# Class-token steps behind the strips, weights centred a step sooner, bias split ahead of the retention

## The edit

The class token's first three steps on TensorE go from strip steps 2, 4, 5 to 7, 9, 11, and its last three from retention steps 0, 1, 2 to 3, 4, 5; they use other PSUM banks. Its second normalisation goes from the end of the strips to retention steps 1 and 2 on VectorE. VectorE subtracts the weight means at strip step 1 instead of 2. The bias split goes ahead of the first rotation. Waits follow.

```diff
-        cls_bank = ps[:, 2, :]
+        cls_bank, cls_rest = ps[:, 3, :], ps[:, 4, 256:512]
-        CLS_STEPS = (2, 4, 5)
+        CLS_STEPS = (NG, NG + 2, NG + 4)
# GpSimd
-            cls_root(19)
-
             for k in range(STEPS):
...
+                if k == 1:
+                    cls_root(19)
# ScalarE, retention
-                if k == 1:
+                if k == 4:
                     act.wait_ge(s_setup, 24)
+                    act.wait_ge(s_state, 2 * k + 1)
                     for h in range(NH):
-                        last = nc.scalar.activation(ccol[:, 2 + h:3 + h], cls_bank[:, 4 + h:5 + h],
+                        last = nc.scalar.activation(ccol[:, 2 + h:3 + h], cls_rest[:, 4 + h:5 + h],
# VectorE, strips
-                if k == 2:
+                if k == 1:
                     dve.wait_ge(s_wmean, 1)
                     nc.vector.tensor_tensor(wproj[:, :], wall[:, PROJ:PROJ + 3 * D], weight_means,
                                             ALU.subtract).then_inc(s_wproj, 1)
...
-            cls_norm(14, ch2, cxn2)
-            cls_scale(14, cxn2)
# VectorE, retention
+            split_bias()
             for k in range(NSLOT + 6):
                 if k < NSLOT:
                     rotate(k)
                 if k == 0:
-                    split_bias()
                     nc.vector.tensor_copy(tri_b[:, :], const("tri"))
-                if k in (0, 2):
-                    class_token(3 + k)
+                if k == 0:
+                    class_token(2)
+                if k == 1:
+                    cls_norm(14, ch2, cxn2)
+                if k == 2:
+                    cls_scale(14, cxn2)
                 if 0 <= k - 2 < NSLOT:
                     mask_scores(k - 2)
+                if k == 3:
+                    class_token(3)
+                if k == 4:
+                    setup(24)
+                if k == 5:
+                    class_token(5)
# TensorE, class_token
                 if step == 0:
                     pe.wait_ge(s_wproj, 1)
                     pe.wait_ge(s_setup, 7)
+                    pe.wait_ge(s_strd, NG - 1)
# TensorE, strips: turn of strip g
-                    if g == 1:
-                        pe.wait_ge(s_setup, 14)
# TensorE, project(0)
-                    pe.wait_ge(s_setup, 14)
# TensorE, keys_values
+                if t == 4:
+                    pe.wait_ge(s_setup, 25)
# TensorE, from_state
-                if t == 0:
-                    pe.wait_ge(s_setup, 27)
# TensorE, retention
-                if k < 3:
-                    class_token(3 + k)
+                if 3 <= k < 6:
+                    class_token(k)
```

More of the change, by code:

```diff
@@ L689, in class_token @@
                     setup(8)
-                    nc.vector.tensor_copy(ccol[0:64, 0:1], pa[0:64, 0, 0:1]).then_inc(s_setup, 1)
+                    nc.vector.tensor_copy(ccol[0:64, 0:1], cls_bank[0:64, 0:1]).then_inc(s_setup, 1)
                 if step == 1:
@@ L693, in class_token @@
                     nc.vector.tensor_copy(cqkv.rearrange("p (a e j) -> p e a j", a=3, e=2),
-                                          pa[0:1, 0, 0:192].rearrange("p (e a j) -> p e a j", a=3, e=2)).then_inc(s_setup, 1)
+                                          cls_bank[0:1, 0:192].rearrange("p (e a j) -> p e a j", a=3, e=2)).then_inc(s_setup, 1)
                     setup(11)
@@ L700, in class_token @@
                     setup(13)
-                    nc.vector.tensor_scalar(P[:, PRING - 1, :], pa[:, 0, 256:320], GAMMA ** -256.0, None, ALU.mult).then_inc(s_state, 1)
+                    nc.vector.tensor_scalar(P[:, PRING - 1, :], cls_bank[:, 256:320], GAMMA ** -256.0, None, ALU.mult).then_inc(s_state, 1)
                     nc.vector.scalar_tensor_tensor(ch2, cv, cst1[:, 4:5], crow, ALU.mult, ALU.add).then_inc(s_setup, 1)
@@ L704, in class_token @@
                     setup(22)
-                    nc.vector.tensor_copy(ccol[0:64, 1:2], cls_bank[0:64, 0:1])
+                    nc.vector.tensor_copy(ccol[0:64, 1:2], cls_rest[0:64, 0:1])
                     nc.vector.tensor_tensor(cbase, ch2, cxn2, ALU.add).then_inc(s_setup, 1)
@@ L708, in class_token @@
                     setup(26)
-                    nc.vector.tensor_tensor(cy, cls_bank[0:1, 64:128], b2t[0:1, :], ALU.add)
+                    nc.vector.tensor_tensor(cy, cls_rest[0:1, 64:128], b2t[0:1, :], ALU.add)
                     nc.vector.scalar_tensor_tensor(ctmp, cxn2, 1.0, wrt[0:1, :], ALU.mult, ALU.mult,
@@ L987, in class_token @@
                     pe.wait_ge(s_setup, 7)
-                    nc.tensor.transpose(pa[0:64, 0, 0:1], cxn, const("ident", 1)[:, 0:1]).then_inc(s_setup, 1)
+                    pe.wait_ge(s_strd, NG - 1)
+                    nc.tensor.transpose(cls_bank[0:64, 0:1], cxn, const("ident", 1)[:, 0:1]).then_inc(s_setup, 1)
                 if step == 1:
                     pe.wait_ge(s_setup, 9)
-                    mm(pa[0:1, 0, 0:192], ccol[0:64, 0:1], wall[0:64, PROJ:PROJ + 3 * D],
+                    mm(cls_bank[0:1, 0:192], ccol[0:64, 0:1], wall[0:64, PROJ:PROJ + 3 * D],
                        start=True, stop=True).then_inc(s_setup, 1)
@@ L995, in class_token @@
                     for u in range(2):
-                        last = mm(pa[64 * u:64 * u + 64, 0, 256:320], ck, cv, start=True, stop=True)
+                        last = mm(cls_bank[64 * u:64 * u + 64, 256:320], ck, cv, start=True, stop=True)
                     last.then_inc(s_setup, 1)
@@ L999, in class_token @@
                     pe.wait_ge(s_setup, 21)
-                    nc.tensor.transpose(cls_bank[0:64, 0:1], cxn2, const("ident", 1)[:, 0:1]).then_inc(s_setup, 1)
+                    nc.tensor.transpose(cls_rest[0:64, 0:1], cxn2, const("ident", 1)[:, 0:1]).then_inc(s_setup, 1)
                 if step == 4:
@@ L1003, in class_token @@
                     for h in range(NH):
-                        last = mm(cls_bank[:, 4 + h:5 + h], wall[0:64, FF1 + 128 * h:FF1 + 128 * h + 128], ccol[0:64, 1:2],
+                        last = mm(cls_rest[:, 4 + h:5 + h], wall[0:64, FF1 + 128 * h:FF1 + 128 * h + 128], ccol[0:64, 1:2],
                                   start=True, stop=True)
@@ L1009, in class_token @@
                     for h in range(NH):
-                        last = mm(cls_bank[0:1, 64:128], ccol[:, 2 + h:3 + h], w2t[:, h, :],
+                        last = mm(cls_rest[0:1, 64:128], ccol[:, 2 + h:3 + h], w2t[:, h, :],
                                   start=(h == 0), stop=(h == NH - 1))
```

## What the kernel has to compute

```python
y = relu(batchnorm(conv1_w @ x + conv1_b))                 # 64 -> 16 channels
wdyn = conv2_w @ y + conv2_b                                # 9 taps for each pixel
h = sum over 9 shifts of shifted(x) * wdyn                  # (4096 tokens, 64)
h = concatenate([cls_tok, h])                               # 4097 tokens
n = layernorm(h)
Q, K, V = xpos_rope(n @ W_Q), xpos_rope(n @ W_K, downscale=True), n @ W_V
h = h + ((Q @ K.T) * D) @ V                                 # D[i, j] = 0.96875 ** (i - j) for i >= j, else 0
n = layernorm(h)
w = n @ wr + br
top = the int(0.5 * 4097) - 1 tokens of largest w
f = gelu(n @ w1 + b1) @ w2 + b2
out = h + n + (f * w for tokens in top, 0 for the others)
```

## Baseline

| | |
|---|---|
| time, median of 3 | 128.63 us (127.56 to 129.21) |
| profiled execution, its time | 128.98 us |
| profiled core's span (slowest; all: 123.7 to 127.1) | 127.1 us |
| TensorE busy | 98.1 us (77%) |
| VectorE busy | 89.0 us (70%) |
| ScalarE busy | 66.7 us (52%) |
| GpSimd busy | 55.1 us (43%) |
| chain that ended last | PE 39%, DVE 31%, POOL 12%, issue 6%, DMA 6%, ACT 3% |
| granted TensorE clock by stretch | 13 to 21 us: 1.00; 21 to 36: 0.80; 36 to 48: 0.64; 48 to 56: 0.63; 56 to 80: 1.00 |

### Profiler output for the unedited kernel

The page is one execution under the profiler, slowest core; times in us unless marked ns, Lnnn a source line. Parts: engine busy times, 40 slices in busy tenths (PEclk is TensorE's granted clock), DMA queues, the critical chain, the costliest instruction groups (busy, mean ns, idle before and its releaser), DMA issues.

```text
span 127.1 us, 3551 instructions; the slowest of 8 cores (123.7 to 127.1 us)
## 1 busy us (share of the span) xinstructions
PE 98.1 (77%) x1317; PEld 68.9 (54%) x1317; DVE 89.0 (70%) x346; ACT 66.7 (52%) x216; POOL 55.1 (43%) x88
## 2 busy tenths in 40 slices
PE   3919998866779868999999989739992999699000
PEld 1203767665545547888888877533562467367000
DVE  3300628976965198458677999677998789987991
ACT  4018884275468012122478669999880577374000
POOL 1102744996581042144435754898970438000000
PEclk9995999997555695599999999985699599999975
DMA  4999922332117600000000000000000000000077
GB/s 130 114 236 315 407 108 57 80 77 59 36 36 172 156 2 5 0 0 5 0 5 5 5 0 5 3 0 5 0 3 0 5 0 0 5 0 0 0 172 159
DMA packets 10418, 7.53 MB, mean 59 GB/s; under 512 B 8738, under 2 KB 9634, under 8 KB 10146
## 3 DMA queue, kind: packets, MB, share of 16 engines
q1 hardware_dynamic: 10256, 6.94, 21.5%
q10 hardware_dynamic: 146, 0.37, 1.0%
HBM read 5.21 MB, written 2.10 MB: 58 GB/s over the span
## 4 chain that ended last, share of the span: by engine, by line
PE 39%; DVE 31%; POOL 12%; issue 6%; DMA 6%; ACT 3%; SPq 0%; DVEq 0%; POOLq 0%
DMA xin<-in_x_dram 6%; PE pa L1097 6%; DVE xn L819 5%; PE pa L981 4%; DVE terms L776 4%; PE banks L1178 4%; PE banks L1194 4%; POOL st L462 3%; DVE hrow L827 3%; PE banks L1040 3%; PE banks L1132 3%; PE banks L1108 2%; POOL st L478 2%; PE banks L970 2%; DVE hnorm L952 2%
## 5 line engine op out<-in xcount | busy, mean ns | idle before, releaser
L776 DVE TENSOR_TENSOR terms<-pa,trig 128x512 f32<-128x512 f32 x16 | 10.3, 683 | 6.0 <-PE pa L1097 6.0
L566 ACT ACTIVATE V<-pa 128x256 f32<-128x256 f32 x8 | 3.1, 383 | 20.3 <-DVE terms L776 20.3
L1097 PE MATMUL pa<-wall,xT 128*128 128x192 bf16 x96 | 11.1, 276 | 2.2 <-ACT V L566 2.2
L494 POOL TENSOR_TENSOR qk<-terms 128x256 f32<-128x256 f32 x8 | 5.8, 729 | 15.9 <-DVE terms L776 15.9
L1178 PE MATMUL banks<-xT,wall 128*128 128x512 f16 x36 | 12.1, 485 | 0.0
L1097 PEld LDWEIGHTS pa<-wall,xT 128*128 128x128 f16 x96 | 9.0, 109 | 3.5 <-DVE terms L776 2.3
L592 ACT ACTIVATE hnorm<-X,st 128x64 f32<-128x64 f32 x32 | 10.7, 337 | 0.2
L1194 PE MATMUL banks<-late,hid 128*64 128x64 f32 x256 | 9.9, 227 | 0.0
L970 PE MATMUL banks<-ones_b 128*128 128x512 bf16 x17 | 8.3, 633 | 2.1 <-DVE units L631 2.1
L725 DVE TENSOR_TENSOR taps<-banks,early 126x320 f32<-126x320 f32 (+1 forms) x14 | 5.8, 452 | 5.4 <-PE banks L1040 5.3
L604 ACT ACTIVATE hid<-banks,late 128x512 f32<-128x512 f32 x12 | 8.0, 686 | 2.7 <-PE banks L1178 2.7
(11 more groups left out here) (168 smaller groups left out, 248.4 us busy)
## 6 DMA issues: line engine op xcount, KB each, us to landing
trig<-in_position_tables_dram SPq DMA_DIRECT2D x2, 1024.0 KB, 13.0
X<-h_scratch SPq DMA_DIRECT2D x4, 256.0 KB, 4.5
out_dram<-hnorm SPq DMA_DIRECT2D x8, 128.0 KB
h_scratch<-hrow SPq DMA_DIRECT2D x12, 80.0 KB, 2.2
late<-in_late_dram SPq DMA_DIRECT2D x1, 601.5 KB, 9.9
xin<-in_x_dram SPq DMA_DIRECT2D x2, 272.0 KB, 7.6
xin<-in_x_dram SPq DMA_DIRECT2D x2, 256.0 KB, 7.7
early<-in_early_dram ACTq DMA_DIRECT2D x1, 361.5 KB, 3.4
```

What stands on the lines that cost most here:

```text
L776: nc.vector.tensor_tensor(terms[:, 2 * ring:2 * ring + 2, :].rearrange("p t (g n) -> p t g n", g=4)[:, :, 2 * u:2 * u + 2, :], src.unsquee ...
L1097: last = mm(projected[:, 2 * u:2 * u + 2, :, c, :], xT[:, 128 * n:128 * n + 128], wall3[:, i, PROJ:PROJ + 3 * D].rearrange("p (e a j) -> p ...
```

## Measured

The edit saved 1.1% of the run time.

The kernel after takes 127.11 us (median of 10 runs) against 128.76 us before in the same comparison (10 runs, 127.56 to 129.51). The ratio is 0.9887, with a 95% interval of 0.9849 to 0.9925: 1.1% faster, or 1.65 us between the medians.

What follows compares the result with a forecast made beforehand. The prediction took the first stage to be held up by in-order engines waiting on one another. Its terms, -2.3 + 0.9 - 0.9 + 0.3 = -2.0 us, gave 126.6 us, between 124.3 and 128.8.

Steps and rivals of the forecast that it cites:

- The strips: Convolution strips of the first stage: sooner centring and class steps leaving gain 3.0 us if all carries through, counted as 2.3.
- the sooner centring: In the strips, weight means subtracted one step sooner: weights ready near 18.5 us, 1.7 us gained at the fifth patch.
- the class steps' leaving the strips: Among the strips, where TensorE waits 1.54 us for a class-token operand: about 1.3 us more gained.
- Class products among the last turns: At the last turns, where TensorE goes from turn to turn: products of 0.48 and 0.39 us, together 0.9 us lost.
- The bias split: In the retention, moved from between the first two rotations into the wait for the first projection: 0.9 us gained.
- The class steps in the retention: In the later, TensorE-bound retention steps, class steps give back about 0.3 us.
- The clock: TensorE waits at the turns keep the granted clock low longer in the retention: gain used up, 129.8 us; no own chance.

## Looking back

### Why the prediction came close, and where it was wrong

The time measured, 127.11 us (1.65 us faster), lies near the 126.6 us forecast (2.0 us faster) and on the forecast side. The main cause of the gain is that VectorE subtracts the weight means one strip step sooner and splits the bias while it waits for the first projection. With these two alone the kernel took 126.25 us, ratio 0.9803 (0.9737 to 0.9868). The class token's move, which gives the change most of its lines, costs: alone it made the kernel 1.7% slower (ratio 1.0169, 1.0067 to 1.0272). The forecast of the whole came out near by luck: on cores at full clock only 0.6 us was gained, and the rest, about 1 us, is put down to slow cores that were no longer there, which the forecast had not counted. All that follows is counted from a core's first masked taps, where VectorE's work on the strips begins, on cores whose TensorE clock was full between 44 and 56 us of the execution. Term by term:

- **The strips, forecast 2.3 us gained.** TensorE's turn of the fifth strip to feature-major came 23.6 us in before and 21.0 after: 2.6 us. Of these, the sooner centring alone gave 1.6 (22.0; 1.7 had been worked out), and the class steps' leaving the strips the rest (1.0 against 1.3). The mechanism was right, and it nearly all carried through, although the prediction had marked it down from 3.0.
- **Class products among the last turns, forecast 0.9 us lost.** From the fifth turn to the first projection it was 3.8 us before and 5.2 after: 1.4 us. The products came to 0.73 and 0.41 us in the chain of waits after, together 0.25 us over the forecast. The wait on the other engine was not counted: VectorE stood idle 1.76 us until the first of them was there and made the last strip's parts only then, which fits the rest of the loss but was not tried alone. With the class token's first three steps put back among the strips and all else as after, the first projection came at 26.0 us against 26.2 after, so this half of the move took back what it gave.
- **The bias split, forecast 0.9 us gained.** From the first projection to the second rotation it was 5.9 us before and 4.8 after: 1.1 us. Added to the centring alone, the split's move brought the second rotation from 31.9 to 30.6 us: 1.3 us. The forecast was undersized, since the prediction took a projection at 2.08 us, read on the slowest core at the low clock (1.2 GHz), while cores back at full clock (2.4 GHz) took 1.15 us. To the router's last sum the split gained 1.5 us there (100.7 to 99.2 us).
- **The class steps in the retention, forecast 0.3 us lost: the step that failed.** From the second rotation to the end of the last it was 25.3 us before and 27.0 after, 1.7 us lost. The prediction put the class token's last three TensorE steps, moved from the retention's steps 0 to 2 to its steps 3 to 5, at 0.3 us, rightly as a loss but with no row behind the size. In the first two steps TensorE still waits for VectorE and ScalarE: on one core of before at full clock the feed-forward product of the class token took 0.60 us between a wait of 0.50 us and one of 1.10 us for V. At steps 3 to 5 the chain of waits is TensorE alone, each class product lengthens it, and a step went from 4.03 us to 4.35 and 4.72. Besides, the second normalisation, which the prediction gave no price, takes 1.8 us of VectorE ahead of the third rotation (3.0 us after the second before, 3.5 after): 0.5 us of the loss lies there and 1.2 us behind it. With the last three class steps left out of the kernel after, it took 124.53 us, and a step was 4.03 us again; with only the strips' half of the class move undone the loss stayed (127.04 us).
- **The clock, put up as the way to a slower kernel.** These four terms sum up to 0.6 us gained on a core at full clock (2.6 - 1.4 + 1.1 - 1.7; from the first masked taps to the router's last sum 102.1 us before and 101.5 after), not 1.65. The time is that of the slowest core. Before, two of eight cores stood at the low clock until 39.7 and 39.5 us after the first masked taps and needed 104.5 and 104.2 us for what the others did in 102; after, none of 16 cores in two executions needed more than 101.7. The slowest core's span was 127.1 us before, that of the slowest core at full clock 126.2, and after it was 125.3. So the clock helped where it had been feared. The TensorE page of the Trainium skill (TensorE: Matmul & The Clock Gate, section What's actually happening) says that the clock has two levels, 1.2 and 2.4 GHz, and that the window in which activity is watched runs free of the kernel's start, so that the point of transition varies. The trace of before agrees as to the point: with one program, the low stretch ahead of the retention ended 26.5 to 29.5 us after the first masked taps on its eight cores.

That the low stretches explain the slow cores is read from their matmul counts at equal busy time (108 against 193 in 12 us, with the split alone moved). Why after has none so late stays open. With centring and split alone, one profiled core was slow in the first execution (103.1 us) and none in the second (at most 100.9 us), so the class steps in their old places do not always bring one. But over all its runs the slowest core spanned 125.4 to 126.5 us in 6 of 12, where full-clock cores of the profiled executions took at most 123.7; after stayed at 125.4 or below in 15 of 16, where full-clock cores took up to 125.3. This fits the idea that the late class steps help to keep the clock up, and no run isolates it. The kernel with the two parts alone spreads more, 124.97 to 128.28 us, against 126.42 to 127.23 us for after beside it: its lead over after is 0.8 us in the median and about 1.1 us by the ratios (0.9803 against 0.9888), less than the 2.1 us on the path, and the two intervals overlap slightly.

### What to carry to other kernels

A small step between engines is priced by where it stands: here, from the third rotation on, three tiny steps cost 0.7 us from places where TensorE still waited in part, and 1.9 us in the full steps of the pipeline, where each product and the longer group behind it stood in the chain. When a change moves several things, the parts that pay may be the small ones, so try them without the big one. On several cores compare core by core from a common event of the kernel and look at each core's clock first; the median of the times mixes work gained with the chance of one slow core.

### What the runs showed of the hardware that was not expected

- The clock fell or stayed low at different moments on the eight cores of one execution of one program: means of 0.61 to 1.00 between 44 and 56 us with the split alone moved. What the engine did just before does not always tell a core that falls from one that doesn't, as in this pair. With centring and split moved, busy time of cores 6 and 4 of one execution:

```profile
core 6: us, PE busy (x) PEld busy (x) DVE busy (x) ACT busy (x) POOL busy (x), PEclk, DMA share, GB/s
...
44.00:46.00 2.00, 1.42 (x15) 1.40 (x16) 1.13 (x5) 0.38 (x1) 1.41 (x2) 0.93 0.03 8
46.00:48.00 2.00, 2.00 (x28) 1.55 (x26) 1.05 (x2) 0.87 (x2) 0.87 (x2) 0.50 0.00 0
core 4: us, PE busy (x) PEld busy (x) DVE busy (x) ACT busy (x) POOL busy (x), PEclk, DMA share, GB/s
...
44.00:46.00 2.00, 1.26 (x15) 1.23 (x16) 1.13 (x5) 0.38 (x1) 1.41 (x2) 1.00 0.04 8
46.00:48.00 2.00, 1.98 (x35) 1.69 (x34) 1.79 (x4) 0.75 (x2) 0.70 (x2) 1.00 0.00 0
```

  Core 6 was the busier from 44 to 46 us, with the same instructions, and fell to half the clock; core 4 kept it.
- Moving the bias split alone shortened the path by 1.6 us at full clock (100.5 against 102.1 us, on the one core that kept it) and came to nothing in the time (1.0012); the seven others did not keep it and needed 101.9 to 104.6 us.
- One class product of four one-column matmuls took 0.53 us of the chain after, and the group of 16 behind it 0.61 us instead of 0.47: with the 0.14 us that this one grew by, 0.67 us, as much as the retention's eight score products of 128 columns (0.65 us).
